# A two-layer language-model tower on one core: position rows fetched as table slices, the graph applied ahead of the projection, every engine's order rewritten

## The chip, the cores and the metric

One Trainium2 chip, one of its eight cores. The metric is the device time of one execution in microseconds. Before the change it is 456.68 us, the median of three runs (455.52 to 457.79).

## The reference, cut to what matters

64 sequences of 128 tokens, 64 features. The first stage looks up a position embedding, norms it over the sequence, projects it and gathers it over a graph of equal tokens:

```python
pos_index = (length - arange(T) * (seq != 0)) * (seq != 0)      # 0 for a token 0
pe  = emb_table[pos_index]                                       # [b, t, h]
pe  = pe / max(sqrt(sum(pe * pe, axis=1)), EPS)
h_n = einsum('bth,oh->bto', pe, W_in)
h   = einsum('bji,bjh->bih', A_in, h_n) + b_oah                  # A_in: equal, earlier, not 0; columns / their sum
h   = h + rnn(layernorm(h))          # tanh recurrence over the batch axis: hidden 64, 128 positions side by side
h   = h + experts(layernorm(h))      # 8 experts of 64 -> 128 -> 64, the best 2 of a softmax weigh
h   = h + attention(layernorm(h))    # softmax(x x^T / 8) x
h   = h + one_of_32(layernorm(h))    # 32 experts of 64 -> 16 -> 64, the best one
```

The position indices of a sequence run down by one from token to token, except at tokens 0, where the index is 0; so the rows of a sequence are a slice of the table in reverse order, with the rows of the zero tokens replaced. The projection and the graph are both linear, so they may be applied in either order, and so may the division by the norm, which is one number per feature.

## The kernel before, in words

The sequences are worked on in 16 groups (`NG`) of four (`GS`); a tile of a group is 128 tokens by 4 x 64 features, and `H` holds all groups in SBUF for the whole program. The program has two halves. The **front** half takes a group through embedding, recurrence and the eight experts; the **back** half takes it through attention and the 32 experts. Each engine has its own list of steps for a round, `front(i)` and `back(i)`, written out by hand, and in a round works on several groups at different depths: `step(embed, i)` and `step(down, i - 4, 3)` stand in the same list. `run` (L249) unrolls the first rounds, loops over the steady ones and unrolls the last; all of `front` is run before any of `back` on every engine. Engines meet by semaphores that count groups or steps, so there is no common round: a step waits for what it needs, and all that stands behind it on its engine waits too.

What the front does with a group before the experts (the steps that the change touches):

- SP loads the tokens and the positions, each broadcast to 128 partitions (`load_group`, L286), two DMAs a group; the positions were worked out by VectorE (L855 to L863), stored to DRAM and read back.
- VectorE compares the positions with the partition number (`one_hot`, L962), and TensorE multiplies the table's halves by it (`embed`, L583) into PSUM bank `ps_t`: three passes of 512 columns. ScalarE squares and sums (`pe_squares`, L442) and copies out (`pe_out`, L451). POOL makes the inverse norms and scales `W_in` by them (`scale_w_in`, L382).
- TensorE projects (`project`, L592, fp32), ScalarE and VectorE split the result into two fp16 parts (`hn_out` L456, `hn_low` L979), TensorE gathers them over the `graph` that VectorE built with `equal_tokens` (L969) from four 128x128 comparisons (`gather`, L600). The extra column of the gather gives the degree; `degree`, `inverse_degree`, `embedded` (L986 to L1002) write `H`.
- `stats_in` and `stats_out` on VectorE, `rstd_of` on POOL (L360) and `normalise` on ScalarE are each layer norm; `turn_x1` (L610), `x1T_out`, `rnn_input` (L626), `rnn_step` and `tanh` the recurrence; `states_back` adds it.

The expert stage of a group is `up` (8 matmul pairs of 512 columns), `gelu` and `hidden_high` on ScalarE, `hidden_low` and `weigh` (L1105) on VectorE, `down` on TensorE and `expert_sum` on POOL (L372), besides the short chains `top2` and `softmax8` on VectorE. In TensorE's list it is `up` of groups i - 4 and i - 3 and `down` of i - 4. In the back list it is `turn_x3`, `scores`, `context` for attention, and `first` of i - 4 and `second` of i - 5 for the 32 experts. VectorE's preparation of weights stands between its rounds: `prepare_up` after front round 0, `prepare_down` after round 2, `prepare_first_bias` and `prepare_second_bias` after back rounds 0 and 1. The four lists are ended by these calls:

```python
run(pool, front, 4, (prepare_router, prepare_first))   # L402
run(act, front, 4)                                     # L527
run(pe, front, 4)                                      # L739
run(dve, front, 5, (prepare_up, None, prepare_down))   # L1165
run(dve, back, 6, (prepare_first_bias, prepare_second_bias))   # L1242
```

## Time and profile before

| | |
|---|---|
| time, median of 3 | 456.68 us (455.52 to 457.79) |
| span of the profiled execution | 460.0 us; its own time is not told apart from the span |
| TensorE matmul, busy | 394.2 us (86%) |
| TensorE weight load, busy | 292.8 us (64%) |
| VectorE, busy | 393.2 us (85%) |
| ScalarE, busy | 326.7 us (71%) |
| POOL, busy | 307.2 us (67%) |
| DMA | 10.77 MB, nearly all in the first 80 us |

The page divides the span into 40 slices of 11.5 us. The front half runs to about 306 us, the back half from there. Busy time of TensorE counts the whole latency of a matmul, so matmuls of one group overlap: read their pace from start to start. A row of the timeline has the start, the duration, the engine, the line and the operands; "idle before" in brackets names what ended the wait.

### The profile page before, as it was taken

How to read it: one execution, taken by the hardware profiler on the slowest of the kernel's cores; microseconds unless marked ns; L12 is line 12 of the kernel's file. 1: busy time of each engine (PE TensorE's matmuls, PEld its weight loads, DVE VectorE, ACT ScalarE, POOL GpSimd, SP SyncE). 2: the span in 40 equal slices, each digit the busy share in tenths (PEclk: the TensorE clock that was granted, in tenths of full speed). 3: DMA queues.
4: the chain of work that ended last, by engine and by line, in shares of the span. 5: the costliest groups of instructions: out<-in, count | busy, mean ns of one | idle time of the engine just before them, and what ended most of it. 6: DMA issues, size and time to landing. Idle time of an engine off the chain costs nothing.

```text
span 460.0 us, 14562 instructions
## 1 busy us (share of the span) xinstructions
PE 394.2 (86%) x4208; PEld 292.8 (64%) x4208; DVE 393.2 (85%) x1558; ACT 326.7 (71%) x803; POOL 307.2 (67%) x530
## 2 busy tenths in 40 slices
PE   0238999999999999999999999854589999999996
PEld 0125577676677676767667767633477778777764
DVE  4386679999969999999996989986348999999995
ACT  1134689889869888988985978833447888887763
POOL 5376338766847866866784775774676788878731
PEclk9999999999869999999996999985558999999999
DMA  1733332000000000000000000000000000000011
GB/s 45 225 93 94 101 105 70 3 0 0 0 0 0 0 0 0 0 0 0 0 0 0 0 2 2 2 2 0 0 0 2 14 11 23 23 12 23 14 36 36
DMA packets 13787, 10.77 MB, mean 23 GB/s; under 512 B 9344, under 2 KB 11584, under 8 KB 13632
## 3 DMA queue, kind: packets, MB, share of 16 engines
q1 hardware_dynamic: 13760, 10.45, 8.1%
q8 instruction: 13, 0.21, 0.2%
q14 instruction: 14, 0.11, 0.1%
HBM read 8.33 MB, written 2.11 MB: 23 GB/s over the span
## 4 chain that ended last, share of the span: by engine, by line
PE 43%; DVE 29%; issue 14%; ACT 5%; POOL 3%; DMA 2%; DVEq 2%; POOLq 0%; SPq 0%; ACTq 0%
PE ps_dn L706 5%; PE ps_t L753 5%; DVE hTl L1102 4%; PE ps_x L820 4%; PE ps_t L760 4%; DVE prod L1113 3%; DVE graph L973 3%; PE ps_t L746 2%; ACT x L438 2%; PE ps_xp L623 2%; DMA W<-weights 2%; PE ps_dn L805 2%; PE ps_up L678 2%; PE ps_dn L691 2%; PE ps_up L679 1%
## 5 line engine op out<-in xcount | busy, mean ns | idle before, releaser
L489 ACT ACTIVATE hT<-ps_up,W 128x512 f32<-128x512 f32 x128 | 85.6, 680 | 6.6 <-PE ps_up L679 5.4
L378 POOL TENSOR_TENSOR H<-H,prod 128x256 f32 (+1 forms) x64 | 52.1, 814 | 45.8 <-DVE prod L1113 42.8
L706 PEld LDWEIGHTS ps_dn<-W,hT 128*128 128x128 f32 x512 | 69.1, 197 | 5.6 <-ACT hT L489 0.6
L706 PE MATMUL ps_dn<-W,hT 128*128 128x64 f32 x512 | 66.0, 273 | 0.0
L380 POOL TENSOR_TENSOR H<-H,prod 128x256 f32 (+1 forms) x64 | 51.7, 807 | 8.3 <-POOL H L378 3.3
L678 PE MATMUL ps_up<-XS,w_hi 128*128 (+1 forms) x128 | 51.5, 402 | 0.8 <-ACT hT L489 0.8
L679 PE MATMUL ps_up<-XS,w_lo 128*128 (+1 forms) x128 | 51.3, 401 | 0.0
L1113 DVE TENSOR_TENSOR prod<-ps_dn,CW 128x512 f32<-128x512 f32 x64 | 43.7, 683 | 3.2 <-PE ps_dn L706 1.8
L1102 DVE TENSOR_TENSOR hTl<-hT,hTh 128x512 f16<-128x512 f32 x64 | 45.6, 713 | 0.7 <-ACT hTh L495 0.6
L495 ACT ACTIVATE hTh<-hT 128x512 f16<-128x512 f32 x64 | 40.3, 630 | 1.5
L438 ACT ACTIVATE x<-H,nmr_att,rstd_att 128x64 f32 (+1 forms) x64 | 22.9, 429 | 18.7 <-POOL nmr_att L370 9.5
L473 ACT ACTIVATE state<-ps_xp,rnn_bias 128x64 f32<-128x64 f32 x64 | 19.8, 310 | 22.1 <-PE ps_xp L623 20.9
L691 PE MATMUL ps_dn<-b_parts,ones 96*128 96x512 bf16 x64 | 25.2, 393 | 7.7 <-DVE prod L1113 7.6
L623 PEld LDWEIGHTS ps_xp<-state,whh_bd 128*128 128x128 f32 x128 | 23.5, 219 | 12.6 <-issue 9.8
L706 PE MATMUL ps_dn<-w_hi,hTh 128*128 128x64 f16 x256 | 30.3, 196 | 0.6 <-DVE hTl L1102 0.6
L706 PEld LDWEIGHTS ps_dn<-w_hi,hTh 128*128 128x128 f16 x256 | 24.4, 100 | 9.2 <-DVE hTl L1102 1.5
L706 PE MATMUL ps_dn<-w_hi,hTl 128*128 128x64 f16 x256 | 30.2, 196 | 0.0
L706 PE MATMUL ps_dn<-w_lo,hTh 128*128 128x64 f16 x256 | 30.2, 196 | 0.0
L447 ACT ACTIVATE pe_sq<-ps_t 64x128 f32<-64x128 f32 x64 | 16.4, 263 | 18.5 <-PE ps_t L590 18.4
L438 ACT ACTIVATE x<-H,nmr_rnn,rstd_rnn 128x64 f32 (+1 forms) x64 | 23.0, 433 | 8.8 <-POOL nmr_rnn L370 8.8
L623 PE MATMUL ps_xp<-state,whh_bd 128*128 128x64 f32 x128 | 28.4, 308 | 0.4 <-ACT state L473 0.4
L706 PEld LDWEIGHTS ps_dn<-w_lo,hTh 128*128 128x128 f16 x256 | 23.7, 100 | 7.7 <-issue 1.1
(226 smaller groups left out, 1366.5 us busy)
## 6 DMA issues: line engine op xcount, KB each, us to landing
tok_b<-tok SPq DMA_DIRECT2D x16, 256.0 KB, 2.9
pos_b<-pos_scratch SPq DMA_DIRECT2D x16, 128.0 KB, 3.2
out<-H SPq DMA_DIRECT2D x16, 128.0 KB, 2.0
W<-weights SPq DMA_DIRECT2D x1, 1740.0 KB, 8.8
W<-weights SPq DMA_DIRECT2D x1, 161.0 KB, 2.3
tok_i<-tok SPq DMA_DIRECT2D x1, 32.0 KB, 2.1
tok_ci<-tok_cols SPq DMA_DIRECT2D x1, 32.0 KB, 2.0
emb_last<-emb_tail SPq DMA_DIRECT2D x1, 24.0 KB, 2.1
```

The lines of the kernel that those rows point to most:

```text
L378: pool.tensor_tensor(Hg3(m), Hg3(m), prod[:, k, :, 0, :], ALU.add).then_inc(sum_a, 1)
L380: pool.tensor_tensor(Hg3(m), Hg3(m), prod[:, k, :, 1, :], ALU.add).then_inc(sum_b, 1)
L438: last = act.activation(dst[:, s, 0:D], Hg(g)[:, s * D:(s + 1) * D], ACT.Identity, bias=nmr[k][:, s:s + 1], scale=rstd[k][:, s:s + 1])
L489: act.activation(hT[:, e % 4, :], ps_up[e % 2][:, :], ACT.Gelu, bias=w("b1")[:, e:e + 1], scale=1.0 / WS).then_inc(gelu_rdy, 1)
L495: act.activation(hTh[:, e // 2 % 2, :], hT[:, e % 4, :], ACT.Copy).then_inc(high_rdy, 1)
L623: pe.matmul(ps_xp[:, k * HALF:(k + 1) * HALF], whh_bd[:, :], state[:, prev, :], start=False, stop=True, skip_group_check=True).then_inc(st ...
L678: pe.matmul(ps_up[e % 2][:, :], w1_hi[:, e * H1:(e + 1) * H1], xs, start=True, stop=False)
L679: pe.matmul(ps_up[e % 2][:, :], w1_lo[:, e * H1:(e + 1) * H1], xs, start=False, stop=True).then_inc(up_mm, 1)
L691: pe.matmul(ps_dn[p % 2][:, :], ones3[:, :], b2_parts[:, 2 * p * D:(2 * p + 2) * D].unsqueeze(1).broadcast_to([96, GS, 2 * D]), start=True ...
L706: last = pe.matmul(ps_dn[p % 2][:, c:c + D], hid[:, s * T:(s + 1) * T], wgt, start=False, stop=True, skip_group_check=True)
L1102: dve.tensor_tensor(hTl[:, e // 2 % 2, :], hT[:, e % 4, :], hTh[:, e // 2 % 2, :], ALU.subtract).then_inc(low_rdy, 1)
L1113: dve.tensor_tensor(prod[:, p % 2, :, :, :], ps_dn[p % 2][:, :].rearrange("p (s k d) -> p s k d", s=GS, k=2), cw.unsqueeze(3).broadcast_to ...
```

## The change

- **Positions.** No one-hot. The table is stored reversed and doubled (256 rows), each row with five parts: two fp16 parts of the scaled row and three bf16 parts of its squares, 640 bytes. VectorE makes these parts once, SP writes them to DRAM (`emb_scratch`). For each sequence SP reads a start row from SBUF into a register (`value_load`) and loads 128 table rows from there, ahead of time into `stage`; `hand_over` copies a group's four windows to `win` once the matmuls of the group before have read it, with a second small DMA for the mask.
- **Norms.** 12 matmuls of one column (`norms`) sum the squares, VectorE adds the share of the zero tokens (`norm_sums`), POOL takes the inverse root (`inverse_norms`). `W_in` is scaled no more: ScalarE scales the gathered rows as it copies them out (`gathered_out`, two instructions of 128 columns).
- **Order.** `gather` multiplies windows by graph, 8 matmuls of 128 columns; `project` comes after it, two fp32 matmuls of 128 columns for pairs of sequences, and four of one column for the degrees. `hn_out`, `hn_low`, `pe_squares`, `pe_out` and `scale_w_in` are gone. `turn_x1`, `x1T` and `rnn_input` work on pairs of sequences too.
- **Weights.** Loaded in three parts; the middle and late ones are issued by ScalarE's queue at the start. All preparation of the back half is moved to the start: VectorE's between front rounds 0 to 2, POOL's ahead of round 0.
- **Lists.** All eight lists are new. On TensorE `up` is now of groups i - 5 and i - 4, `down` of i - 5 and i - 6, `first` of i - 5 and `second` of i - 6. `run` takes both lists and a shift: VectorE does `back(0)` and `back(1)` in the rounds of `front(20)` and `front(21)`, POOL `back(0)` and `back(1)` in those of `front(19)` and `front(20)`; TensorE and ScalarE, with a shift of 9, do all of `front` first.

```diff
+def run(eng, front, ftop, back, btop, shift, between=()):
+    calm = NG + min(shift, 0)
+    own = max(btop + 1, ftop - shift)
+    for i in range(ftop + 1):
+        front(i)
+    with eng.Fori(ftop + 1, calm) as i:
+        front(i)
+    for i in range(calm, NG + max(ftop, shift + own)):
+        if i < NG + ftop:
+            front(i)
+        if 0 <= i - NG - shift < own:
+            back(i - NG - shift)
+    with eng.Fori(own, NG) as j:
+        back(j)
+    for j in range(NG, NG + btop):
+        back(j)
...
-    def load_group(g):
-        sp.dma_start(tok_b[:, bass.ts(g, GT)], tok_flat[bass.ts(g, GT)].partition_broadcast(P)).then_inc(grp_ld, 16)
-        sp.dma_start(pos_b[:, bass.ts(g, GT)], pos_flat[bass.ts(g, GT)].partition_broadcast(P)).then_inc(grp_ld, 16)
-    load_group(0)
-    sp.dma_start(W[:, early:], weights[:, early:]).then_inc(w_late, 16)
...
+    def load_tokens(g):
+        sp.dma_start(tok_b[:, bass.ts(g, GT)], tok_flat[bass.ts(g, GT)].partition_broadcast(P)).then_inc(tokb_ld, 16)
+    def stage_windows(g, dst):
+        for s in range(GS):
+            first_row = sp.value_load(start_row[0:1, bass.ds(g * GS + s, 1)], min_val=0, max_val=T)
+            sp.dma_start(dst[:, s * ROW:(s + 1) * ROW], emb_dram[bass.ds(first_row, T), :]).then_inc(stage_ld, 16)
+    def hand_over(g, windows):
+        sp.dma_start(win[:, :, :].rearrange("p s c -> p (s c)"), windows).then_inc(win_ld, 16)
+        sp.dma_start(mask_g[:, :], mask_c[:, bass.ts(g, GS)]).then_inc(win_ld, 16)
+    load_tokens(0)
+    sp.wait_ge(rows_rdy, 1)
+    sp.dma_start(emb_dram.rearrange("(h p) c -> p h c", h=2), rows[:, :, :]).then_inc(emb_st, 16)
+    sp.wait_ge(emb_st, 16)
+    sp.wait_ge(start_rdy, 1)
+    sp.dma_start(mask_g[:, :], mask_c[:, 0:GS]).then_inc(win_ld, 16)
+    for s in range(GS):
...
+        first_row = sp.value_load(start_row[0:1, s:s + 1], min_val=0, max_val=T)
+        sp.dma_start(win[:, s, :], emb_dram[bass.ds(first_row, T), :]).then_inc(win_ld, 16)
+    stage_windows(1, stage[:, GS * ROW:])
+    with sp.Fori(1, NG - 1) as g:
+        hold(sp, tokb_ld, g * 16 + 16)
+        load_tokens(g + 1)
+        hold(sp, stage_ld, g * 64)
+        hold(sp, win_ld, g * 32 + (WIN0 - 32))
+        hold(sp, ss_mm, g)
+        hold(sp, gath_mm, g)
+        hand_over(g, stage[:, bass.ds(g % 2 * (GS * ROW), GS * ROW)])
+        stage_windows(g + 1, stage[:, bass.ds((g + 1) % 2 * (GS * ROW), GS * ROW)])
+    sp.wait_ge(stage_ld, NG * 64 - 64)
...
+    def inverse_norms(t):
...
     def front(i):
+        step(expert_sum, i - 5, 0)
+        step(inverse_norms, i)
         step(rstd_of, i - 1, "rnn", x1_rdy)
-        step(scale_w_in, i)
-        step(expert_sum, i - 4, 1)
+        step(expert_sum, i - 5, 1)
+        step(expert_sum, i - 5, 2)
+        step(expert_sum, i - 5, 3)
         step(rstd_of, i - 2, "moe", x2_rdy)
-        step(expert_sum, i - 4, 2)
-        step(expert_sum, i - 4, 3)
-        step(expert_sum, i - 3, 0)
-    run(pool, front, 4, (prepare_router, prepare_first))
...
+        step(rstd_of, i, "att", x3_rdy)
+        step(rstd_of, i - 2, "ffn", x4_rdy)
...
-    run(pool, back, 7)
+        step(normalise_ffn, i - 2)
+        step(add_context, i - 1)
+    prepare_router()
+    prepare_first()
+    run(pool, front, 5, back, 7, 3)
...
+    def gathered_out(t):
+        act.wait_ge(gath_mm, t + 1)
+        wait_pos(act, h1_mm, t)
+        act.wait_ge(rn_rdy, t + 1)
+        for j in range(GS // 2):
+            last = act.activation(gathT[:, j, :], ps_t[:, j * T:(j + 1) * T], ACT.Copy, scale=pe_rn[:, j:j + 1])
+        last.then_inc(gathT_rdy, 1)
...
+    run(act, front, 4, back, 6, 9)
...
+    def norms(t):
+        if isinstance(t, int) and t == 0:
+            pe.wait_ge(zero_rdy, 1)
+        ended(pe, x1T_rdy, t - 1)
+        windows_in(t)
+        ended(pe, ss_rdy, t)
+        for j in range(GS // 2):
+            for c in range(3):
+                for r in range(2):
+                    s = 2 * j + r
+                    last = pe.matmul(ps_x[r * HALF:(r + 1) * HALF, j:j + 1], win_b[:, s, (2 + c) * D:(3 + c) * D],
+                                     mask_g[:, s:s + 1], start=(c == 0), stop=(c == 2), skip_group_check=True)
+        last.then_inc(ss_mm, 1)
+    def gather(t):
+        ended(pe, h1_rdy, t)
+        ended(pe, gathT_rdy, t)
+        windows_in(t)
+        pe.wait_ge(graph_rdy, t + 1)
+        for j in range(GS // 2):
+            for c in range(2):
+                for r in range(2):
+                    s = 2 * j + r
+                    last = pe.matmul(ps_t[r * HALF:(r + 1) * HALF, j * T:(j + 1) * T], win[:, s, c * D:(c + 1) * D],
+                                     graph[:, s, :], start=(c == 0), stop=(c == 1), skip_group_check=True)
+        last.then_inc(gath_mm, 1)
...
+        ended(pe, gathT_rdy, t + 1)
+        ended(pe, h1_rdy, t)
+        for s in range(GS):
+            pe.matmul(ps_t[:, GD + s:GD + s + 1], graph[:, s, :], ones_h[:, :], start=True, stop=True)
+        for j in range(GS // 2):
+            last = pe.matmul(ps_t[:, j * 2 * D:(j + 1) * 2 * D], gathT[:, j, :], w("w_in"),
...
+        ended(pe, ss_rdy, n + 2)
+        for j in range(GS // 2):
+            last = pe.transpose(ps_x[:, j * T:(j + 1) * T],
+                                x1[:, 2 * j:2 * j + 2, :].rearrange("p r d -> p (r d)"), ident[:, :])
...
+        step(up, i - 5, 2)
+        step(rnn_step, i - 3, 3)
+        step(down, i - 6, 7)
+        step(project, i - 1)
+        step(up, i - 5, 3)
+        step(states_back, i - 3)
+        step(down, i - 5, 0)
+        step(up, i - 5, 4)
+        step(gate, i - 4)
+        step(up, i - 5, 5)
+        step(down, i - 5, 1)
+        step(up, i - 5, 6)
+        step(norms, i)
+        step(down, i - 5, 2)
+        step(up, i - 5, 7)
+        step(down, i - 5, 3)
+        step(down, i - 5, 4)
+        step(up, i - 4, 0)
+        step(down, i - 5, 5)
+        step(gather, i)
+        step(up, i - 4, 1)
+        step(rnn_step, i - 2, 2)
+        step(down, i - 5, 6)
...
+        step(context, i - 1)
+        step(first, i - 5, 0)
+        step(first, i - 5, 1)
+        step(turn_x4, i - 3)
+        step(second, i - 6, 0)
+        step(turn_x3, i)
+        step(second, i - 6, 1)
+        step(first, i - 5, 2)
+        step(second, i - 6, 2)
+        step(turn_route, i - 4)
...
+    run(pe, front, 6, back, 6, 9)
...
-    def one_hot(t):
-        dve.wait_ge(grp_ld, t * 32 + 32)
-        wait_pos(dve, pe_mm, t)
-        pos = pos_b[:, bass.ts(t, GT)]
-        dve.tensor_scalar(onehot[:, :], pos, part_id[:, :], None, ALU.is_equal)
-        dve.tensor_scalar(onehot_l[:, :], pos[0:96, :], float(T), None, ALU.is_equal).then_inc(onehot_rdy, 1)
+    def norm_sums(t):
+        dve.wait_ge(ss_mm, t + 1)
+        wait_pos(dve, pool_t, t)
+        dve.tensor_tensor(pe_ss[:, :], ps_x[:, 0:GS // 2], zero_ss[:, bass.ds(t, 1), :].rearrange("p a j -> p (a j)"),
+                          ALU.add).then_inc(ss_rdy, 1)
...
-    run(dve, front, 5, (prepare_up, None, prepare_down))
...
-    run(dve, back, 6, (prepare_first_bias, prepare_second_bias))
+    prepare_up()
+    run(dve, front, 6, back, 8, 4, (prepare_down, prepare_first_bias, prepare_second_bias))
```

## Rows read from the trace of the kernel before

**Rows 1.** page, busy strip of 40 equal slices: TensorE's granted clock in tenths.

```profile
PEclk9999999999869999999996999985558999999999
```

**Rows 2.** windows: span, busy PE, PEld, DVE, ACT, POOL, clock, DMA, GB/s.

```profile
160.00:180.00 20.00, 19.00 (x211) 14.15 (x210) 19.75 (x77) 17.77 (x46) 14.99 (x23) 1.00 0.00 0
360.00:380.00 20.00, 20.00 (x280) 15.54 (x280) 19.92 (x92) 16.54 (x37) 16.22 (x32) 1.00 0.07 17
```

**Rows 3.** chain that ended last, in order of time: start, duration in us, what.

```profile
141.27 0.69 DVE graph L973
...
157.30 0.69 DVE graph L973
...
256.98 0.69 DVE graph L973
```

**Rows 4.** timeline of VectorE: start, duration, line, operation, operands; full and late round.

```profile
185.60 0.35 DVE L966 TENSOR_SCALAR onehot<-pos_b,part_id 128x512 f16 x1
...
186.06 0.18 DVE L1022 TENSOR_TENSOR ldiff<-logit,lmax 128x32 f32<-128x32 f32 x1
...
187.84 1.26 DVE L1037 SCALAR_TENSOR_TENSOR rest<-pick,ldiff 128x32 f32<-128x32 f32 x1
...
284.18 0.17 DVE L1037 SCALAR_TENSOR_TENSOR rest<-pick,ldiff 128x32 f32<-128x32 f32 x1
```

**Rows 5.** timeline of POOL in the same full round.

```profile
187.75 0.61 POOL L390 TENSOR_TENSOR w_in_n<-W,pe_rn 64x256 f32<-64x256 f32 x1
188.32 0.72 POOL L378 TENSOR_TENSOR H<-H,prod 128x256 f32 x1
```

**Rows 6.** timeline of TensorE: first back rounds, then two steady ones.

```profile
315.45 1.06 PE L746 MATMUL ps_t<-ident,x 128*64 128x128 f32 x4 [9.21 <-ACT x L438]
317.19 2.08 PE L753 MATMUL ps_t<-x3T 64*128 64x128 f32 x8 [0.68 <-ACT x3T L532]
...
323.54 1.03 PE L746 MATMUL ps_t<-ident,x 128*64 128x128 f32 x4 [1.62 <-ACT x L438]
...
357.49 1.16 PE L753 MATMUL ps_t<-x3T 64*128 64x128 f32 x8
...
364.81 1.16 PE L753 MATMUL ps_t<-x3T 64*128 64x128 f32 x8
```

**Rows 7.** groups of VectorE by form: busy us, mean ns, idle before.

```profile
L982 DVE SCALAR_TENSOR_TENSOR hn_lo<-ps_t,hn_hi 128x256 f16<-128x256 f32 x16 | 6.7, 418 | 3.1 <-ACT hn_hi L460 3.1
```

**Rows 8.** timeline of TensorE: the first `up`, then parts of a full round.

```profile
53.48 0.59 PE L678 MATMUL ps_up<-XS,w_hi 128*128 128x512 f16 x1
...
181.50 0.62 PE L589 MATMUL ps_t<-onehot,emb_p 128*64 128x512 f16 x2
...
183.56 0.17 PE L664 MATMUL ps_r<-gate_hi,XS 128*128 128x8 f16 x1
183.59 0.17 PE L665 MATMUL ps_r<-gate_lo,XS 128*128 128x8 f16 x1
...
188.43 1.10 PE L596 MATMUL ps_t<-w_in_n,peT 64*128 64x64 f32 x8
```

**Rows 9.** timeline of VectorE between the halves of the program.

```profile
307.15 0.69 DVE L1113 TENSOR_TENSOR prod<-ps_dn,CW 128x512 f32<-128x512 f32 x1 [0.89 <-POOL H L380]
...
308.68 0.39 DVE L913 TENSOR_SCALAR W<-W 96x512 f32<-96x512 f32 x1
...
314.35 0.68 DVE L922 TENSOR_TENSOR f_pick<-f_pick,own 32x512 bf16<-32x512 bf16 x1
```

**Rows 10.** timeline of the start, all engines.

```profile
14.82 0.35 DVE L966 TENSOR_SCALAR onehot<-pos_b,part_id 128x512 f16<-128x512 bf16 x1 [5.12 <-DMA pos_b<-pos_scratch]
```

**Rows 11.** timeline of SP: one DMA issue.

```profile
28.85 0.34 SPq L287 DMA_DIRECT2D tok_b<-tok  x1
```

**Rows 12.** DMA issues: count, KB each, median us to landing.

```profile
tok_b<-tok SPq DMA_DIRECT2D x16, 256.0 KB, 2.9
...
W<-weights SPq DMA_DIRECT2D x1, 161.0 KB, 2.3
```

More of the change, by code:

```diff
@@ L569, in back @@
-                step(normalise, i, "att", x3, ctx_mm, x3_rdy)
-                step(high_half, i - 2)
-                step(relu, i - 4, 0)
-                step(x3T_out, i)
-                step(relu, i - 4, 1)
-            run(act, back, 5)
+            mid, late = COLS["_mid"], COLS["_late"]
+            act.dma_start(W[:, mid:late], weights[:, mid:late]).then_inc(w_mid, 16)
+            act.dma_start(W[:, late:], weights[:, late:]).then_inc(w_late, 16)
+            act.wait_ge(consts, 1)
+            act.activation(warm[:, :], neg_half[:, :], ACT.Gelu)
@@ L579, in _, with windows_in @@
             pe.wait_ge(ids, 5)
-            pe.wait_ge(w_ld, 32)
             pe.wait_ge(prep, 1)
-            def embed(t):
-                wait_pos(pe, h1_rdy, t)
-                pe.wait_ge(onehot_rdy, t + 1)
-                for k in range(2):
-                    pe.matmul(ps_t[0:D, :], emb_p[:, k, :], onehot[:, :], start=(k == 0), stop=False)
-                pe.matmul(ps_t[0:D, :], emb_l[:, :], onehot_l[:, :], start=False, stop=True).then_inc(pe_mm, 1)
+            def windows_in(t):
+                pe.wait_ge(win_ld, WIN0 if isinstance(t, int) and t == 0 else t * 32 + WIN0)
@@ L597, in project @@
                                      start=True, stop=True)
[L598 to L608 removed]
+                last.then_inc(h1_mm, 1)
@@ L866, in _ @@
+            last.then_inc(zero_rdy, 1)
             dve.wait_ge(ids, 1)
@@ L1273 @@
         "b_oah": every(x["L0_tok_b_oah"]),
+        "gate": twice(x["L0_ffn_gate_w"]),
+        "gate_b": every(x["L0_ffn_gate_b"]),
         "w1": twice(up.transpose(1, 0, 2).reshape(64, -1)),
```

466 lines of the change are left out of this document (212 added, 254 removed).

## The prediction, made before the changed kernel was run

> **What bounds the kernel now.** I read the strips of the page first, then windows, the chain and the timeline of one round. The expert stage fills most of the span; TensorE's granted clock is at its upper level (2.4 GHz) there except for two short stretches, and falls to the lower level (1.2 GHz) between the halves of the program [rows 1]. In the expert stage VectorE is busy 19.75 of 20 us, TensorE 19.00, ScalarE 17.8 and POOL 15.0 [rows 2]. The chain of waits shows the pitch of a group: the same `graph` instruction 16.03 us apart [rows 3]. So VectorE sets the pitch, with TensorE 0.8 us behind it (0.95 x 16.03 = 15.2). The timeline shows that VectorE is also held up: the 128x32 instruction `rest` takes 1.26 us in a full round and 0.17 us in a late one [rows 4]. It begins 0.09 us after POOL's `w_in_n` product and ends with POOL's `H` sum behind it [rows 5]. When POOL works on SBUF, some VectorE instructions wait.
>
> In the back half a group takes 7.32 us (364.81 less 357.49 [rows 6]) and both engines are full [rows 2]. Its first rounds are another thing: TensorE waits 9.21 us for the first normalised group and then needs 8.09 us a round (323.54 less 315.45), at the lower clock, with a chain of normalise, turn, copy, scores, exp, context in series [rows 6].
>
> The execution profiled has a span of 460.0 us, 3.3 us (0.7%) above the median of 456.68 us. I sum differences on its span and apply them to the median.
>
> **Step 1, the full expert rounds.** VectorE loses `one_hot` (185.60 to 186.06: 0.46 us) [rows 4] and `hn_low` (0.42, of which I count 0.4) [rows 7], and gains `norm_sums`, a 128x2 sum: no less than nothing, no more than the 0.17 of the short instruction in [rows 4]; I take 0.1. Net -0.75 us. POOL loses the 0.61 us `w_in_n` product, the first of the two blockers of `rest` [rows 5]. What VectorE wins by that lies between 0 and the whole stall, 1.26 - 0.17 = 1.1 us. But another POOL sum still falls there, and all orders are new; I take 0.3. New pitch 16.03 - 0.75 - 0.3 = 15.0 us. The Trainium skill (SBUF — State Buffer, section "Who interferes with whom") says that a VectorE instruction with two SBUF inputs and a GpSimd instruction that reads SBUF exclude each other for the whole instruction. By that rule the whole 1.1 us goes only if no POOL instruction meets `rest` (the pitch would be 14.2 and TensorE's 14.5 the bound), and [rows 4, 5] agree as far as they go.
>
> TensorE loses the three 512-column passes of `embed` (0.62 for the first two, 0.7 with the third), the eight fp32 passes of the old projection (1.0 of the 1.10), half of `turn_x1` and the old `gather` (8 short ones of 0.03 = 0.24; that pace is 183.59 less 183.56) [rows 8]; with a quarter for `turn_x1` that is 2.2 us. It gains 16 tiny matmuls for norms and degrees (16 x 0.03 = 0.5; at most 16 x 0.14, the pace of the fp32 projection), 8 of 128 columns for the gather (between 0.03 and 0.14 each; I take 0.06, so 0.5) and two fp32 matmuls of 128 columns, four passes of 1.16 / 8 (0.5) [rows 6, 8]. The RNN input has the same columns in twice the instructions: nothing to 0.2. Net -0.7: TensorE would need 14.5 us, still under VectorE's 15.0. ScalarE loses the squares and copies; it had 2 us to spare, so nothing comes of it.
>
> How many rounds: before, 12 rounds carry the work of a group's front together with an expert stage, then 4 lighter ones take 307.15 - 256.98 = 50.2 us [rows 3, 9]. After the change experts begin one round deeper (`up` of group i - 4 at the end, `down` of i - 5), so 11 rounds are full and 5 are light. Before: 12 x 16.03 + 50.2 = 242.6. After: 11 x 15.0 + 50.2 + 12.5 - 0.5 = 227.2. **-15.4 us.** The two stretches at the lower clock I leave as they are.
>
> **Step 2, the lead-in.** Before, the first `onehot` runs at 14.8 us and the first `up` at 53.5 [rows 10, 8]. After, the table rows are first built (about ten VectorE instructions, say 2.7 us in all, behind early weights of twice the 161 KB that landed in 2.3 us, beside late ones: near 6 us [rows 12]), stored, and read back. SP needs for the first group one mask copy and four times a register read and a load. An issue costs 0.34 us [rows 11]. The read is in no row: no less than an issue, no more than a transfer of this size and its landing, 2.9 us [rows 12]; I take 1.2, nearer to the issue because it moves four bytes. The Trainium skill (DMA: Bandwidth & Descriptors, section "Latency and other measured facts") puts a register load at 0.6 us or more; with 0.6 the sum would be 2.4 us shorter. Sum: 6 + 2.7 + 2.5 for the store + 0.34 + 4 x 1.54 + 2.9 = 20.6 us, +5.8 on the first gather. The path of the first group loses squares, `w_in_n`, `hn` copy and half of the matmuls (some 5 us of engine latencies), but the bias preparation, which VectorE did between the halves (308.68 to 315.03: 6.3 us [rows 9]), now stands before `embedded(0)`: +1. From there the new order needs one more round before `up`, in which rounds are shorter (gather, copy, projection, degree instead of seven hops): 38.7 / 3 = 12.9 us a round become four of about 10.2, +2. The late weights travel on ScalarE's queue from the start and are no term. **+8 us** (+5.8 + 1 + 2, less 0.8 because one `up` fewer stands ahead of the first full round).
>
> In a steady round SP issues 7 transfers and 4 reads, 7 x 0.34 + 4 x 1.2 = 7.2 us: covered by a 15.0 us round. The new windows are handed over after `gather(t-1)` and wanted by `norms(t)`; between them TensorE's list holds about 7.8 us of matmuls, against 0.7 + 2.9 + some 0.5 for the copy. That cover hides it; without it each us late is one us a round.
>
> **Step 3, the changeover.** Statistics of groups 0 and 1 are taken by VectorE in its rounds 20 and 21 and their `rstd` by POOL in rounds 19 and 20, ahead of or between the last expert sums; the 6.3 us of bias preparation are gone from here. So group 0 can be normalised while TensorE does its last `down`, and `turn_x3(0)` follows at once: **-9 us** of the 9.21 [rows 6]. Late next: POOL's sums of group 15, behind which `rstd(1)` stands. VectorE's last product already waits 0.89 us for a POOL sum [rows 9], and about four sums of 0.72 us and more follow it; with statistics and normalising group 1 is ready some 8.5 us after TensorE's end, just when the chain of group 0 lets it in.
>
> **Step 4, a deeper back half.** TensorE's back round now carries `first` of i - 5 and `second` of i - 6 (before i - 4 and i - 5). One more serial round (+8.1), one full round fewer (-7.3), one more draining round with a `first` and a `second` (12 passes of 0.22 and 52 of 0.03, +4.3): **+5.1 us**. Its pitch of 7.32 stays: its operations are the same.
>
> Sum: -15.4 + 8 - 9 + 5.1 = -11.3 us; 456.7 - 11.3 = 445.4, in round terms **446 us**. Its own range is 437 to 453: 0.5 us either way on the pitch (x 11), the read from 0.34 to 2 us (x 4, once), 2 us on the lead-in.
>
> **Rivals.**
> *The clock stays up in the changeover.* TensorE no longer idles 9.21 us before the back half. Turn, scores and context take 2.3 us less a round at 2.4 GHz (scores alone 2.07 against 1.16 [rows 6]); five serial rounds give 11.4 us: 435. Against it: in the serial rounds TensorE works less than half the time. The Trainium skill (TensorE: Matmul & The Clock Gate, Part 1) has the clock fall after idleness and rise with activity, and [rows 1, 6] agree for the fall after 9.21 us.
> *VectorE's gain is refilled.* The removed 0.75 us are only won if the new order meets POOL no more often than the old; four 128x128 `graph` instructions and `rest` are in new places. If the pitch stays 16.03, 11 x 1.0 comes back: 457.
> *SP's queue becomes the bound (slower).* Place: the register reads. At r us a read the first group comes 4 (r - 1.2) later and a fill round cannot be shorter than 2.4 + 4 r. At 2.5 us a read this costs 5 + 3 x 2.9, which eats the gain; at 3 us it is 7 + 3 x 4.9 = 22, so 467; above 3.15 us (15.0 less 2.4, over 4) every full round is longer too. For it: no row shows a read. Against: 3 us is more than a whole transfer.
> *The halves do not overlap as said.* TensorE's and ScalarE's lists never mix front and back rounds (shift 9); only VectorE's and POOL's do. If `rstd(0)` still ends behind the last sums, the 9 us stay: 455.
>
> **How the numbers follow.** Half a per cent, about 2.3 us, is what a measurement of this kernel can tell from no change. Chances: forecast 0.53, clock 0.15, refilled 0.13, SP 0.11, no overlap 0.08. Faster: 0.52 + 0.15 + 0.03 of the last = 0.70. Same (454.4 to 459): 0.07 of the refilled, 0.05 of the last, 0.01 = 0.13. Slower: 0.11 + 0.06 = 0.17. The range 432 to 459 reaches from the clock rival less 3 us to the refilled one plus 2, and leaves out SP's 0.11 and some 0.05 of tails.
>
> **What would show it.** Pitch of `graph` in full rounds 15.0 us, VectorE still busy over 19.5 of 20, `rest` shorter; first `up` near 61.5; first `turn_x3` within 1 us of the last `down`; serial rounds near 8.1 us at the lower clock. If VectorE shows gaps while SP issues back to back, or `norms` waits for `win`, the forecast is wrong on the slower side; a pitch below 14.5 us or serial rounds of 5.8 us, on the faster.

## The result, and the profile after

| | before | after |
|---|---|---|
| median of the runs, us | 456.1 (454.0 to 457.8, 4 runs) | 430.6 (430.3 to 431.4, 4 runs) |
| ratio, 95% interval | | 0.9425, 0.938 to 0.947 |
| span of the profiled execution, us | 460.0 | 428.8 |

The change makes the kernel 25.5 us faster. The forecast said 446 with a range of 432 to 459: the direction was right, and the time lies 1.4 us below the range. The profiled execution of before has two stretches at TensorE's lower clock [rows 1] and a mean granted clock of 0.931; its executions with a mean clock of 0.953 have spans of 452.4 to 453.5 us. The profiled execution is longer than the median one, so of the 31.2 us between the two profiled spans 5.7 are not in the medians. After was not run again beside the experiments; its four runs lie within 0.3%, and experiments are set against its 430.6. Before, which did run beside them, has medians of 454.9 to 458.2 us there, so a difference of 2 or 3 us from after rests on the rows shown with it and not on the times. Each ratio to before leaves out executions in the chip's slower state, which the medians of before beside it do not.

Page of after, the strip of the granted clock that answers to [rows 1]:

```profile
PEclk9999999999999999999999999965569999999999
```

No stretch at the lower level is left in the expert stage. The one between the halves is still there, and it no longer needs TensorE's long wait before the back half: the clock falls within the first back round (windows; columns as below):

```profile
279.00:281.00 2.00, 0.77 (x7) 0.63 (x6) 0.89 (x6) 0.00 (x0) 1.71 (x4) 1.00 0.00 0
281.00:283.00 2.00, 0.00 (x0) 0.00 (x0) 1.08 (x9) 1.18 (x4) 1.77 (x5) 0.54 0.00 0
```

The window of a full expert stretch, with the same columns as [rows 2] (length, then busy time of TensorE, its weight loads, VectorE, ScalarE and POOL, granted clock, DMA share, GB/s):

```profile
160.00:180.00 20.00, 19.77 (x252) 15.91 (x251) 19.82 (x82) 18.07 (x44) 15.92 (x27) 1.00 0.23 71
```

TensorE is now as full as VectorE. The chain of waits gives the pitch, here by the RNN input of successive groups (answers to [rows 3]):

```profile
141.13 0.56 PE ps_xp L679 x8
...
155.20 0.56 PE ps_xp L679 x8
...
169.27 0.56 PE ps_xp L679 x8
```

14.07 us a round, where it was 16.03 and 15.0 was forecast. VectorE in one such round (answers to [rows 4]), then POOL beside it ([rows 5]):

```profile
158.76 0.81 DVE L1049 SCALAR_TENSOR_TENSOR graph<-tok_b,tok_c,later 128x128 f16<-128x128 f32 x1
...
161.38 0.21 DVE L1112 SCALAR_TENSOR_TENSOR rest<-pick,ldiff 128x32 f32<-128x32 f32 x1
...
161.62 0.68 DVE L1177 TENSOR_TENSOR hTl<-hT,hTh 128x512 f16<-128x512 f32 x1
...
163.56 0.74 DVE L1123 TENSOR_TENSOR rank<-cand,rank 128x32 f32<-128x32 f32 x1
...
165.47 0.75 DVE L1049 SCALAR_TENSOR_TENSOR graph<-tok_b,tok_c,later 128x128 f16<-128x128 f32 x1
...
168.64 0.35 DVE L1049 SCALAR_TENSOR_TENSOR graph<-tok_b,tok_c,later 128x128 f16<-128x128 f32 x1
```

```profile
161.36 1.04 POOL L404 TENSOR_TENSOR rstd_rnn<-ve_rnn,neg_half 128x4 f32<-128x4 f32 x1 [0.16 <-POOL nm_rnn L401]
...
163.52 0.73 POOL L416 TENSOR_TENSOR H<-H,prod 128x256 f32 x1 [0.16 <-POOL H L414]
```

`rest` is free (0.21 us, was 1.26). Others are held instead: two `graph` of 0.81 and 0.75 against 0.35 (before holds one, in the row below), and `rank`, 128x32, of 0.74: it starts 0.04 us behind a POOL sum and ends with it. The excess of an instruction is its duration less the shortest of that instruction and form; the excesses over 0.1 us in a round fell from 2.7 to 2.0 us, in five places each.

```profile
189.31 0.76 DVE L973 SCALAR_TENSOR_TENSOR graph<-tok_b,tok_c,later 128x128 f16<-128x128 f32 x1
```

The end of the expert stage and the back half, TensorE's timeline (answers to [rows 6]: the first `turn_x3`, the sixth and seventh, two in the steady part):

```profile
275.45 0.19 PE L757 MATMUL ps_dn<-w_hi,hTl 128*128 128x64 f16 x1
275.48 0.60 PE L797 MATMUL ps_t<-ident,x 128*64 128x128 f32 x4
...
316.79 1.06 PE L797 MATMUL ps_t<-ident,x 128*64 128x128 f32 x4
324.04 0.60 PE L797 MATMUL ps_t<-ident,x 128*64 128x128 f32 x4
...
338.97 0.60 PE L797 MATMUL ps_t<-ident,x 128*64 128x128 f32 x4
346.64 0.60 PE L797 MATMUL ps_t<-ident,x 128*64 128x128 f32 x4
```

The 9.21 us before `turn_x3` are gone. The first four rounds, up to 308 us, are 7.92 and three times 8.06 us long, as forecast, and the fifth 9.23. But the steady back round is 7.67, not 7.32. By stages, on the two profiled spans:

| stage | before | after | difference | forecast |
|---|---|---|---|---|
| to the first `up` | 53.5 | 61.2 | +7.7 | +8 |
| first `up` to TensorE's last `down` | 252.8 | 214.3 | -38.5 | -15.4 |
| TensorE's wait before the back half | 9.2 | 0 | -9.2 | -9 |
| first `turn_x3` to the end | 144.6 | 153.3 | +8.8 | +5.1 |

So two terms are off: the expert stage, by far, and the back half. Before's 252.8 us are 10.2 more than the 242.6 that the forecast summed for the same stretch; 7.2 of them are the two stretches at the lower clock.

### The profile page after: what moved, and what is told of

Its sections match the earlier page's. It is cut to its first block, busy times and chain, and to the rows that moved or that the text cites. A ratio compares the mean times of both kernels' runs of the same rounds, so it can differ in the third digit from the quotient of the medians.

```text
span 428.8 us, 15143 instructions
## 1 busy us (share of the span) xinstructions
PE 368.5 (86%) x4388; PEld 283.9 (66%) x4388; DVE 362.8 (85%) x1524; ACT 297.6 (69%) x676; POOL 289.1 (67%) x513
## 3 DMA queue, kind: packets, MB, share of 16 engines
q1 hardware_dynamic: 24992, 17.00, 14.1%
## 4 chain that ended last, share of the span: by engine, by line
PE 52%; DVE 21%; issue 12%; ACT 5%; DMA 3%; POOL 2%; DVEq 2%; SPq 2%; POOLq 0%; ACTq 0%
PE ps_dn L757 7%; PE ps_t L804 5%; PE ps_x L880 5%; PE ps_t L811 4%; PE ps_up L729 3%; PE ps_xp L666 3%; PE ps_up L730 3%; DVE prod L1188 2%; ACT x L471 2%; PE ps_t L797 2%; PE ps_xp L679 2%; DMA W<-weights 2%; PE ps_up L863 2%; PE ps_up L862 2%; PE ps_up L864 2%
## 5 line engine op out<-in xcount | busy, mean ns | idle before, releaser
L509 ACT ACTIVATE hT<-ps_up,W 128x512 f32<-128x512 f32 x128 | 87.4, 684 | 11.0 <-PE ps_up L730 5.1
L757 PE MATMUL ps_dn<-W,hT 128*128 128x64 f32 x512 | 64.1, 268 | 0.0
L414 POOL TENSOR_TENSOR H<-H,prod 128x256 f32 (+1 forms) x64 | 48.0, 750 | 20.0 <-DVE prod L1188 14.7
L416 POOL TENSOR_TENSOR H<-H,prod 128x256 f32 (+1 forms) x64 | 54.0, 843 | 8.0 <-POOL H L414 3.0
L729 PE MATMUL ps_up<-XS,w_hi 128*128 (+1 forms) x128 | 49.5, 387 | 1.0 <-ACT hT L509 1.0
L1177 DVE TENSOR_TENSOR hTl<-hT,hTh 128x512 f16<-128x512 f32 x64 | 49.3, 770 | 0.8 <-ACT hTh L515 0.7
L730 PE MATMUL ps_up<-XS,w_lo 128*128 (+1 forms) x128 | 49.3, 385 | 0.0
L1049 DVE SCALAR_TENSOR_TENSOR graph<-tok_b,tok_c,later 128x128 f16<-128x128 f32 (+1 forms) x64 | 31.6, 495 | 0.1
L480 ACT ACTIVATE gathT<-ps_t,pe_rn 128x128 f32<-128x128 f32 x32 | 9.9, 365 | 28.4 <-PE ps_t L636 28.4
L880 PE MATMUL ps_x<-f_hi,f1h 128*128 128x64 f16 x256 | 28.8, 194 | 0.0
L880 PE MATMUL ps_x<-f_hi,f1l 128*128 128x64 f16 x256 | 28.6, 193 | 0.0
```

Source lines behind the costliest of these rows:

```text
L414: pool.tensor_tensor(Hg3(m), Hg3(m), prod[:, k, :, 0, :], ALU.add).then_inc(sum_a, 1)
L416: pool.tensor_tensor(Hg3(m), Hg3(m), prod[:, k, :, 1, :], ALU.add).then_inc(sum_b, 1)
L509: act.activation(hT[:, e % 4, :], ps_up[e % 2][:, :], ACT.Gelu, bias=w("b1")[:, e:e + 1], scale=1.0 / WS).then_inc(gelu_rdy, 1)
L729: pe.matmul(ps_up[e % 2][:, :], w1_hi[:, e * H1:(e + 1) * H1], xs, start=True, stop=False)
L730: pe.matmul(ps_up[e % 2][:, :], w1_lo[:, e * H1:(e + 1) * H1], xs, start=False, stop=True).then_inc(up_mm, 1)
L757: last = pe.matmul(ps_dn[p % 2][:, c:c + D], hid[:, s * T:(s + 1) * T], wgt, start=False, stop=True, skip_group_check=True)
```

## Experiments

**Was it POOL's product?** It was the first blocker that the forecast named, valued at 0.3 us. One run takes it out of before, one puts it into after.

```diff
 # before, POOL
-pool.tensor_tensor(w_in_n[:, :, :], over_s(w("w_in")[0:D, :], D, D), over_d(pe_rn[:, :]), ALU.mult) ...
+pool.tensor_tensor(w_in_n[:, 0, 0:GS], pe_sc[:, :], pe_rn[:, :], ALU.mult) ...
 # before, TensorE's projection: w_in_n[:, s, :] becomes w("w_in")[0:D, :]
 # after, POOL, behind pe_rn
+pool.tensor_tensor(w_in_n[:, :, :], over_s(w("w_in")[0:D, 0:D], D, D), over_d(neg_half[0:D, :]), ALU.mult)
```

> The kernel before, in which POOL multiplies 4 numbers in place of the 64x256 product w_in_n (0.61 us), and the projection reads the unscaled w_in; nothing else differs. Left out: the division of the embedded rows by their norm. Theory A (the product was what held rest up): rest falls from 1.26 to about 0.2 us, the full round from 16.03 to 15.0 us, over 12 rounds -12 us: near 444. Theory B (another POOL sum takes its place): rest stays near 1.2 us, the round loses 0 to 0.3 us: 453 to 456. Side question, the two stretches at the lower clock: if they come from TensorE's gaps in a 16 us round, A also removes them (-7 us more).

Measured: 449.7 us against 454.9 of before on that chip (ratio 0.989, 0.985 to 0.993). The full round is 15.69 us, and in the profiled execution the clock stays up through the expert stage. VectorE's timeline of one round:

```profile
165.39 0.18 DVE L1036 SCALAR_TENSOR_TENSOR rest<-pick,ldiff 128x32 f32<-128x32 f32 x1
165.93 0.58 DVE L972 SCALAR_TENSOR_TENSOR graph<-tok_b,tok_c,later 128x128 f16<-128x128 f32 x1
...
170.65 1.24 DVE L1101 TENSOR_TENSOR hTl<-hT,hTh 128x512 f16<-128x512 f32 x1
```

`rest` is free as theory A says, but only 0.35 us of the 1.08 reach the round: this `hTl` now takes 1.24 instead of 0.68. Theory B's number is the nearer one.

> The kernel after, with a POOL product of the old one's size (64x256, 0.61 us) put back once a round behind the inverse norms; nobody reads it. POOL has 4 of 20 us to spare, so its own time costs nothing. Theory A (POOL's product cost VectorE most of its stall): the full round grows from 14.07 to 14.7 or more, 11 rounds: +7 us or more, near 438. Theory B: the round grows by 0.2 us at most: 431 to 433.

Measured: 445.1 us (ratio 0.977, 0.973 to 0.981), 14.5 more than after, a full round of 15.39. That is 1.32 us for a product of 0.75, more than either theory gave. VectorE is not its victim this time; it is idle, by the window and by its timeline:

```profile
160.00:180.00 20.00, 17.84 (x226) 13.64 (x226) 18.39 (x83) 14.78 (x36) 15.71 (x25) 1.00 0.21 63
```

```profile
170.57 0.68 DVE L1180 TENSOR_TENSOR hTl<-hT,hTh 128x512 f16<-128x512 f32 x1
...
174.20 0.69 DVE L1191 TENSOR_TENSOR prod<-ps_dn,CW 128x512 f32<-128x512 f32 x1 [1.61 <-POOL H L417]
```

POOL's timeline in the same round:

```profile
170.69 1.46 POOL L405 TENSOR_TENSOR rstd_rnn<-ve_rnn,neg_half 128x4 f32<-128x4 f32 x1
```

The product makes `rstd_rnn` and with it the next sums late, and VectorE's third `prod` waits 1.61 us for a sum. `rstd_rnn` also takes 1.46 us where it takes 1.04 in after: pushed back, it starts 0.12 us behind an `hTl`. That is 0.42 us on top of the 0.75. In the order of after POOL's latency is on the ring product, sum, product, though POOL is idle a fifth of the time: of the chain that ended last POOL has 18% of the span here, and 2% in after. My sentence that its own time costs nothing was wrong.

**What VectorE and TensorE have to spare.**

```diff
 # e3: after, VectorE, before step 6 of top2
+dve.tensor_scalar(onehot[:, :], pos_x[:, :], part_id[:, :], None, ALU.is_equal)
+dve.tensor_scalar(onehot_l[:, :], pos_x[0:96, :], float(T), None, ALU.is_equal)
+dve.scalar_tensor_tensor(out=hn_lo[:, :, :], in0=graph_x, scalar=WS, in1=graph_x, op0=ALU.mult, op1=ALU.subtract)
 # e4: after, TensorE, gather and project
-for j in range(GS // 2):
+for j in list(range(GS // 2)) * 2:
```

> The kernel after, with VectorE work of the removed kind put back once a round (a 128x512 and a 96x512 comparison, and a 128x256 operation for hn_low; 0.7 to 0.9 us), read by nobody. If VectorE bounds the full round, it grows by all of it: 14.07 to about 14.9 us, 16 rounds in all of which some 12 count: +10 us, near 440. If TensorE bounds it: nothing in the full rounds, 431 to 433. Side question: TensorE then waits 0.8 us a round; if its fuller rounds were what kept the clock up, stretches at the lower clock come back (+4 us each).

> The kernel after, in which TensorE does the gather's 8 matmuls and the projection's 2 twice (0.34 + 0.43 us a round); the results are the same. If TensorE bounds the full round: +0.8 us on 14.07, over 11 rounds and with some in the others +9 to +12 us, near 441. If VectorE does: 0 to 0.3 us a round, 431 to 434.

Measured: e3 436.4 us (0.958, 0.955 to 0.962), full round 14.49 us; e4 433.3 (0.952, 0.948 to 0.956), full round 14.06, unchanged. The windows:

```profile
160.00:180.00 20.00, 19.53 (x240) 15.61 (x240) 19.91 (x87) 17.21 (x42) 15.48 (x26) 1.00 0.17 46
```

```profile
160.00:180.00 20.00, 20.00 (x272) 16.73 (x269) 19.91 (x86) 17.91 (x45) 15.97 (x28) 1.00 0.22 62
```

TensorE shows 19.77 of 20 in after and takes 0.77 us more a round without a longer round: busy matmuls overlap what follows, and a share of 0.99 was not a bound. (e4's 2.7 us lie in the first rounds: its first `up` comes 2.5 us later, and the clock falls twice there, near 53 and 63 us.) VectorE's 0.79 us cost 0.42. VectorE's work counts in the round, but not one for one.

**How much is removed work, how much is the order?** Three runs cut the removed kinds of work in before, one puts all of them back into after.

```diff
 # e5, e6, e14: before, VectorE (onehot, onehot_l, hn_lo), 8 columns of each
-dve.tensor_scalar(onehot[:, :], pos, part_id[:, :], None, ALU.is_equal)
+dve.tensor_scalar(onehot[:, 0:8], pos[:, 0:8], part_id[:, :], None, ALU.is_equal)
 # e6, e13: before, TensorE: one embed pass, and for the projection
-last = pe.matmul(ps_t[:, s * D:(s + 1) * D], peT[:, s * T:(s + 1) * T], w_in_n[:, s, :],
+last = pe.matmul(ps_t[:, s * D:(s + 1) * D], ident_b[:, :], ident_b[:, 0:D],
 # e6 and e14 with the edit of e1; e10: after with the edits of e2, e3 and e4
```

> The kernel before, in its own orders, with the VectorE instructions that the change removes cut to 8 columns each (one_hot 2 x 0.09, hn_low 0.1 in place of 0.25 + 0.21 + 0.33 from start to start: 0.5 us less a round). Left out: the one-hot rows and the low half of the projected rows. Theory A (VectorE's work counts one for one): full round 16.03 to 15.5. Theory B (what is freed goes back into held-up instructions or waits, as in the run where adding 0.79 us cost only 0.42): 15.75 or more. Side question: do the two stretches at the lower clock go, as they did when the product went?

> The kernel before, in its own orders, with all three cut: POOL's product, VectorE's one_hot and hn_low, TensorE's two further embed passes and the fp32 passes of the projection. Left out: those parts of the embedding. Theory A (the removed work makes the pitch): full round near 14.4 us, time near 425 to 430 with the stretches gone. Theory B (the removed work gives 0.35 for the product and 0.3 to 0.4 for VectorE, and the new orders give the rest): 15.2 to 15.4 us, time near 443.

> The kernel after with all three kinds of removed work put back once a round: POOL's 64x256 product, VectorE's 0.79 us, TensorE's gather and projection twice. Theory A (the new orders are worth something by themselves, 0.7 us a round by the run of before with all cut, 14.76 against 14.07): full round 15.3 to 15.5, under before's 16.03. Theory B (the new orders fit only the lighter work): 15.9 or more. With the product alone it was 15.39 and with VectorE's work alone 14.49, so a sum of the two would be 15.8. Time 446 to 452. A stretch at the lower clock is likely if TensorE's gap, 0.9 us with the product, grows.

Measured: e5 454.1 us against 458.2 (0.989, 0.981 to 0.997); e6 441.4 (0.964, 0.957 to 0.971); e10 449.1 against 457.5 (0.983, 0.977 to 0.990). Full rounds:

| full round, us | work of before | work of after |
|---|---|---|
| orders of before | 16.03 | 14.76 (e6, seven rounds in a row; three before them 15.47) |
| orders of after | 15.25 (e10) | 14.07 |

By these numbers the removed work is worth 1.2 to 1.3 us and the orders 0.7 to 0.8. The cell of e6 is the weak one. Its profiled execution is the fastest of four (437.6; the others 439.7, 443.1 and 443.2), and at 0.72 us between its two kinds of round the slowest would have some eight more rounds of 15.47 (an estimate). With 15.47 in that cell the removed work would be worth 0.6 in the orders of before and the orders 1.4 for the work of after. The other three cells do not depend on it: the work is worth 1.18 us in the orders of after, the orders 0.78 with the work of before. Theory A of e6 and theory B of e10 are out, and so is my forecast's zero for the orders.

> The kernel before with POOL's product and VectorE's work cut, TensorE's work kept. Left out: the division by the norm, the one-hot rows and the low half of the projected rows. With all three cut the full round was 14.76 to 14.77, with the product alone cut 15.69, with VectorE's work alone cut 15.83 with some rounds of 15.05. Theory A (TensorE's cut gave nothing): 14.8 to 14.9 us, near 441. Theory B (TensorE's 15.04 us of busy time a round was the next bound): 15.0 to 15.3 us, near 444.

Measured: 447.1 us against 458.1 (0.981, 0.971 to 0.991). Its full rounds are 15.47 us, but for one of 14.75, in the same execution; e5 too has rounds of 15.83 and of 15.05. So neither theory's single number holds, and the two rounds of one program show where such differences come from. VectorE, then POOL, at the head of a round of 15.48 and of the one of 14.75:

```profile
184.36 0.77 DVE L1056 TENSOR_TENSOR pick<-rank,lmax 128x32 f32<-128x32 f32 x1
...
185.28 1.23 DVE L1104 TENSOR_TENSOR hTl<-hT,hTh 128x512 f16<-128x512 f32 x1
...
199.83 0.19 DVE L1056 TENSOR_TENSOR pick<-rank,lmax 128x32 f32<-128x32 f32 x1
199.95 0.18 DVE L1090 RECIPROCAL lmax<-lmax 128x4 f32<-128x4 f32 x1
200.06 0.60 DVE L1061 TENSOR_TENSOR picks<-pick 128x32 f32<-128x32 f32 x1
200.58 0.68 DVE L1104 TENSOR_TENSOR hTl<-hT,hTh 128x512 f16<-128x512 f32 x1
```

```profile
184.35 0.72 POOL L381 TENSOR_TENSOR H<-H,prod 128x256 f32 x1
185.23 0.72 POOL L383 TENSOR_TENSOR H<-H,prod 128x256 f32 x1 [0.16 <-POOL H L381]
...
199.83 0.78 POOL L381 TENSOR_TENSOR H<-H,prod 128x256 f32 x1
```

In the first, the POOL sum starts 0.01 us ahead of `pick`, which then takes 0.77 us; the next sum starts 0.05 us ahead of `hTl`, which takes 1.23. In the second `pick` comes in level with the sum and takes 0.19, the sum holds `picks` (0.60) instead, and `hTl` falls into the pause between two sums and takes 0.68. Over the whole round five instructions are held in the first case (2.5 us in all) and four in the second (1.7), which is about the 0.73 us between the rounds. A hundredth of a microsecond decides it, and not only here. Of the 28 times that this `pick` meets a sum between 90 and 235 us in e14, e6 and e5, it is held in 11 (0.73 to 0.77 us; the sum had started 0.01 to 0.04 us ahead) and free in 17 (0.18 to 0.19 us; the sum started behind it, level or at most 0.01 ahead).

The Trainium skill (SBUF — State Buffer, section "Who interferes with whom") has this as an exclusive lock between a VectorE instruction with two SBUF inputs and a GpSimd instruction that reads SBUF. For POOL's sums and its product the rows agree: the held ones (`pick`, `picks`, `hTl`, `rank`, `rest`, `graph`) take two inputs from SBUF, and the reciprocal of `lmax`, with one, passes at 0.18 us in the middle of a sum. For POOL's small instructions they do not: in after `rstd_rnn` (four columns, from SBUF, 1.04 us) is under way when `rest` and `hTl` run, and they take 0.21 and 0.68 us. In e2 the same `rstd_rnn`, started behind an `hTl`, is the one that is held. So what is to be kept apart from VectorE's instructions with two inputs are POOL's wide ones (256 columns here).

**Why did the stretches at the lower clock go?** In before both begin just after the same wait of TensorE. Its windows and, from TensorE's timeline, the wait as it recurs in every full round:

```profile
122.00:124.00 2.00, 1.33 (x10) 1.12 (x10) 2.00 (x9) 1.97 (x5) 1.62 (x5) 0.95 0.00 0
124.00:126.00 2.00, 2.00 (x18) 1.35 (x19) 1.95 (x9) 1.60 (x5) 1.62 (x4) 0.50 0.00 0
...
237.00:239.00 2.00, 1.34 (x9) 0.78 (x9) 2.00 (x10) 2.00 (x6) 1.54 (x5) 1.00 0.00 0
239.00:241.00 2.00, 2.00 (x15) 1.44 (x15) 1.95 (x8) 1.81 (x5) 1.76 (x4) 0.71 0.00 0
```

```profile
190.73 0.39 PE L691 MATMUL ps_dn<-b_parts,ones 96*128 96x512 bf16 x1 [0.67 <-DVE prod L1113]
```

`down` waits 0.67 us for `prod`, and `prod` stands behind `rest` with its 1.26 us. If such gaps let the clock fall, less work for TensorE should bring more falls.

> The kernel before with TensorE's part alone cut: one embed pass of 512 columns in place of three, and the projection as 4 bf16 matmuls in place of 8 fp32 passes (about 0.45 + 1.0 us a round less). Left out: the second and third table rows and the projection by w_in. Theory A (VectorE and POOL set the full round of before, TensorE only follows): full round 16.03 to no less than 15.95, first up up to 3 us earlier (50.8 in the run with all cut), time 452 to 454. Theory B (TensorE's 0.67 us wait a round ties it to the ring of products and sums, so its own work counts): full round 15.7 or less, time under 450.

Measured: 461.4 us against 458.1 (ratio 1.011, 0.998 to 1.024, so not shown slower; all four runs at a mean granted clock of 0.918 to 0.926). The strip of the clock, a window at a fall, and the wait:

```profile
PEclk9999999995999879995999999995558999999999
```

```profile
102.00:104.00 2.00, 0.82 (x6) 0.46 (x4) 2.00 (x10) 2.00 (x5) 1.67 (x4) 1.00 0.00 0
104.00:106.00 2.00, 2.00 (x20) 1.46 (x20) 1.94 (x8) 1.81 (x5) 1.76 (x4) 0.67 0.00 0
```

```profile
190.16 0.39 PE L689 MATMUL ps_dn<-b_parts,ones 96*128 96x512 bf16 x1 [1.18 <-DVE prod L1111]
```

The undisturbed round is still 16.03 us (theory A): TensorE's removed work is worth nothing in the orders of before. It only makes the wait longer, 1.18 us, and the clock falls in every third round, at 3.2 to 3.3 us each (16.72 to 16.94 and 18.40 to 18.58 in place of two of 16.03). In after TensorE's longest wait in a steady full round is 0.2 to 0.3 us and no fall is seen. What decides in which round before loses its clock stays open. The length of one wait does not decide it: e1 has a wait of 0.65 us in every round, at another place, and no fall in its profiled execution; e2 has one of 0.9 us in nearly every round, and one short fall (to 0.50 in the window 116 to 118 us).

**The lead-in.**

```diff
 # e11: SP, each of the two reads of a start row three times
+first_row = sp.value_load(start_row[0:1, s:s + 1], min_val=0, max_val=T)
+first_row = sp.value_load(start_row[0:1, s:s + 1], min_val=0, max_val=T)
 # e12: VectorE's preparations between its rounds
-(prepare_down, prepare_first_bias, prepare_second_bias)
+(prepare_down, None, None, prepare_first_bias, prepare_second_bias)
```

> The kernel after, in which SP reads each start row three times before its load (8 more reads a group). A read took some 0.6 us (0.93 to 1.0 for a read and an issue of 0.34). Theory A (reads count once, in the lead-in, and are hidden in full rounds): first group +5 us, full round 14.07 unchanged, SP's group about 5.8 + 4.8 = 10.6 us under 14 us; the first fill rounds of 9 to 10 us grow by 1 each: 430.6 + 6 to 8 = 437 to 439. Theory B (the windows' hand-over is barely hidden): the full round grows too, 445 or more.

Measured: 448.5 us (0.982, 0.975 to 0.988), +17.9, with the full round unchanged (14.1). SP's issues in the fill of e11:

```profile
47.89 0.52 SPq L306 DMA_DIRECT2D win<-stage  x1
...
51.38 7.31 SPq L302 DMA_DIRECT2D stage<-emb_scratch  x4
...
60.64 0.51 SPq L306 DMA_DIRECT2D win<-stage  x1
```

and the same in after:

```profile
52.32 0.51 SPq L304 DMA_DIRECT2D win<-stage  x1
...
54.84 3.97 SPq L300 DMA_DIRECT2D stage<-emb_scratch  x4
```

Six more reads between the first and the fourth load make 3.97 us into 7.31: a read costs 0.56 us. Both theories missed the fill: SP hands a group over, reads and issues, and waits for the last load to land before the next hand-over, 12.75 us a group here (47.89 to 60.64) and 8.7 in after (43.60 to 52.32). That is serial, so every fill round pays the reads, and the first `up` comes at 79.5 instead of 61.2. In full rounds 14 us hide it.

> The kernel after with VectorE's bias preparation (5.5 us, behind its rounds 1 and 2) put behind its rounds 3 and 4. TensorE waited 5.62 us at 34.27 us for graph(1), behind that preparation. Theory A (all of it stood on the path of the lead-in, where the forecast counted +1): -4 to -5.5 us, first up at 56 to 57 us, 426. Theory B (it is then late in a later round, in which VectorE is 60 to 80% busy): -1 to -3 us, 428 to 429.5.

Measured: 434.5 us (0.952, 0.945 to 0.959), 3.9 slower; first `up` at 64.2. Both theories missed the sign. TensorE's wait for `graph` in e12:

```profile
53.74 0.53 PE L636 MATMUL ps_t<-graph,win 128*64 128x128 f16 x6 [3.84 <-DVE graph L1049]
```

The second gather comes 4.3 us earlier (30.0 for 34.3 us), but the next rounds cannot use it, and the 5.5 us then stand in a round of 14.56 instead of 9.92. Here the preparation was cheapest where the pipeline was emptiest.

**Changeover and back half.**

```diff
 # e8: begin of the back rounds
-run(pool, front, 5, back, 7, 3)      run(dve, front, 6, back, 8, 4, ...)
+run(pool, front, 5, back, 7, 5)      run(dve, front, 6, back, 8, 6, ...)
 # e9: TensorE's back list
-step(router, i - 3)
 step(second, i - 6, 1)
+step(router, i - 3)
 # e7: the four back lists of before, with run(..., back, 5, 9) on TensorE and ScalarE, (back, 6, 4) on VectorE
```

> The kernel after, with VectorE's back rounds shifted by 6 and POOL's by 5 in place of 4 and 3, so that both begin the back half only behind their last front round; the bias preparation stays in the lead-in. Theory A (the overlap made the changeover's -9 us): about 3 to 4 us of it come back, for statistics, rstd and normalising of the first group (the other 5 to 6 are the bias preparation, which is not moved back here): 434. Theory B (TensorE's end is not waited for anyway): 430.6.

Measured: 438.1 us (0.956, 0.950 to 0.962), +7.6. TensorE's timeline:

```profile
283.33 1.03 PE L797 MATMUL ps_t<-ident,x 128*64 128x128 f32 x4 [6.90 <-ACT x L471]
```

Theory A has the mechanism and half of the size: the chain behind VectorE's last products (four POOL sums, `rstd_att`, normalising) leaves TensorE waiting 6.9 us, so the overlap made most of the 9 us by itself.

> The kernel after with one line of TensorE's back list moved: router stands behind second(1) instead of before it. Theory A (the back pitch of 7.68 comes from router being reached 0.1 us before ScalarE's copy of XS is there, and from its 8 matmuls taking 0.52 us in that place against 0.21 in the old order): pitch 7.68 to 7.35 or so, -3 us: 427.5. Theory B (the pitch comes from the depth or from VectorE's order, 7.51 busy of 7.68): unchanged within 0.1 us, 430.5.

Measured: 427.2 us (0.936, 0.930 to 0.942), -3.4, back pitch 7.32. After's own rows, ScalarE's copy and TensorE's timeline:

```profile
346.46 0.60 ACT L556 ACTIVATE XS<-ps_r 128x512 f16 x1
```

```profile
347.20 0.19 PE L833 MATMUL ps_r<-rout_hi,XS 128*128 128x32 f16 x1
...
347.64 0.18 PE L834 MATMUL ps_r<-rout_lo,XS 128*128 128x32 f16 x1
347.72 0.20 PE L880 MATMUL ps_x<-f_hi,f1h 128*128 128x64 f16 x1
```

`router` is reached when the copy has only just ended (347.06), and its 8 matmuls then take 0.52 us. One place later the round is 0.35 us shorter. The page shows no idle time there (TensorE 7.68 of 7.68): only the starts tell.

> The kernel after with the back lists of the kernel before on all four engines (first at i - 4, second at i - 5), front and overlap as after. Theory A (the back half's loss is its order and its depth): pitch 7.32 in place of 7.68 us, one serial round traded back (-5): 422 to 424. Theory B (the order of after fits the overlap, and the old one delays the first rounds): 430 or more.

Measured: **421.9 us** (421.6 to 422.3; ratio 0.920, 0.915 to 0.926), full back round 7.32, four serial rounds instead of five. It beats both kernels: 8.7 us under after, of which e9 accounts for 3.4 and the shallower lists for the other 5.3. Their order changed with their depth, and no run tells the two apart.

## Why the forecast was right and wrong

**Step 1, the failing one.** "New pitch 16.03 - 0.75 - 0.3 = 15.0" is 14.07. The failing terms are the 0.3, and that new orders got no term of their own. By the square of four kernels the work gives 1.18 us in the orders of after (1.05 forecast) and the orders 0.78 with the work of before (0 forecast); through e6 it is 1.27 and 0.69, or 0.6 and 1.4 in its longer rounds. I had bounded what VectorE wins from POOL by the one stall of `rest`, 1.1 us, when the round of before held 2.7 us of such excesses in five places, and any new order deals all of them anew. Single parts do not add up either: the product alone gave 0.35, VectorE's work alone 0.2 in some rounds and 1.0 in others, TensorE's alone nothing, all three 1.27 or 0.56. The sum by the lock rule of the Trainium skill (SBUF — State Buffer, section "Who interferes with whom"), 14.2 with TensorE's 14.5 as the bound, came nearer; TensorE's 14.5 was too high, because I took its busy share for its need (e4). Its condition, that no POOL instruction meets `rest`, was not met: in after `rest` runs beside `rstd_rnn` and is free all the same. Over 11 rounds the term is -21.6 instead of -11.3. The opening and closing rounds gave 9.7 in place of 4.1; this is what is left over of the 38.5, and no run took it apart. The last 7.2 are the stretches at the lower clock "left as they are": that they came from the wait behind `rest` is argued from e1, e13 and the windows and not shown, and the medians hold a part of them only.

**Step 2, right in sum, partly by luck.** +7.7 for +8. The read is 0.56 us, not 1.2, so the figure of the Trainium skill (DMA: Bandwidth & Descriptors, section "Latency and other measured facts": 0.6 us, 2.4 us less in the sum) was nearer than my 1.2; the bias preparation had TensorE wait 5.62 us at the second gather, not 1 (though e12 finds no better place); and SP's serial hand-over, 8.7 us a group, is a floor of the fill rounds, which my rival had at 2.4 + 4 r without the wait for the landing. The steady rounds are covered, as said.

**Step 3, right.** -9.2 for -9; e8 shows the cause. **Step 4:** the deeper and reordered lists cost 5.3 (5.1 forecast for the depth), but "its pitch stays, its operations are the same" failed: +3.4 for the place of one line.

**Rivals.** The clock is low in the serial rounds from 281 us on, so 435 came from nothing that happened. But the forecast put the fall down to the wait of 9.21 us; that wait is gone and the clock falls 6 us into the serial rounds, with TensorE busy 0.77 of 2 us and then idle. VectorE's gain was not refilled, it doubled. SP's queue is a real limit, but only in the fill and at 0.56 us a read: three times the reads made it one of 18 us. (The rival's 2.9 and 4.9 us a fill round go by a round of 9.5 us; by the forecast's own 10.2 they are 2.2 and 4.2, and 467 would be 465.) The halves do overlap.

The range was too narrow on the faster side because every bound on the pitch came from one held instruction.
